# Attention with a spectral layer: value products for three key tiles at a time, and where the products with ones stand

### What does this kernel compute?

```python
# layer 0: x (2, 48, 48, 768), 12 heads of 64, S = 48 * 48 = 2304
qkv = (gn(x).reshape(B, S, dim) @ qkv_w + qkv_b).reshape(B, S, 3, nh, hd)
attn = einsum('bqc,bkc->bqk', q * scale, k)
attn = softmax(attn + rel_h[..., :, None] + rel_w[..., None, :], axis=-1)
x = x + (attn @ v) @ proj_w + proj_b
# layer 1: rfft2 of gn(x), two small complex layers with gelu and softshrink, irfft2
x = x + irfft2(mix(rfft2(gn(x))))
```

### What does the change do?

Value products are made for three slots at a time, after each third slot; the ring has five probability buffers. The products with ones move from slot 2 to slot 3 of a chunk, and behind that slot's other guests, so that they stand directly ahead of the value products. The moves of the sums and the inversion move one slot later.

```diff
 SLOTS = QC * KT
-NPB = 4
+NPB = 5
 NSB = 3
-WB = 2
+WB = 3
+SUM_SLOT = 3
...
-        for m in range(SLOTS):
-            if m % KT == 2 and n * QC + m // KT:
-                before = n * QC + m // KT - 1
-                slots[n][m][1].append(("sum", before // QC, before % QC))
...
+    for chunk in range(NP * QC - 1):
+        slots[(chunk + 1) // QC][(chunk + 1) % QC * KT + SUM_SLOT][1].append(("sum", chunk // QC, chunk % QC))
...
-SUM_SLOTS = [(4, 6, 10, 12, 14)] * LAST + [(3, 3, 3, 3, 3)]
+SUM_SLOTS = [(5, 7, 11, 13, 15)] * LAST + [(4, 4, 4, 4, 4)]
...
-INVERT_SLOT = [9] * LAST + [7]
+INVERT_SLOT = [10] * LAST + [8]
...
-                        if t == 2 and 0 < n * QC + c <= LAST * QC:
+                        if t == SUM_SLOT and 0 < n * QC + c <= LAST * QC:
                             copy_sum(n * QC + c - 1)
```

### Where does the old version spend its time?

One profiled execution on the slowest core, in us unless ns is written; L12 is line 12 of the kernel. 1 busy time (PEld: TensorE's weight loads), 2 busy tenths in 40 slices (PEclk: granted clock), 3 DMA queues, 4 the chain that ended last, 5 costly groups with the idle time before them and its releaser, 6 DMA issues. The chain is left out here.

```text
span 1999.0 us, 29415 instructions; the slowest of 8 cores (1968.4 to 1999.0 us)
## 1 busy us (share of the span) xinstructions
PE 1838.3 (92%) x10734; PEld 1267.0 (63%) x10734; DVE 1480.3 (74%) x1789; ACT 770.1 (39%) x1471; POOL 228.7 (11%) x383
## 2 busy tenths in 40 slices
PE   2999999989947999999999999999999999999977
PEld 1877777889934556565655655555655565566657
DVE  5756564558835889899988998798989987666624
ACT  1544443100003434444444444444444444555431
POOL 0000000000001121212121211112111111111100
PEclk9998999999977999999999999999999999999988
DMA  5355465754367573635354534444453436332123
GB/s 181 117 151 165 136 157 151 217 136 104 86 120 154 130 146 86 158 97 132 97 131 112 133 95 109 124 113 114 103 149 90 110 90 160 102 105 61 36 58 110
DMA packets 191431, 241.03 MB, mean 121 GB/s; under 512 B 28435, under 2 KB 179575, under 8 KB 189063
## 3 DMA queue, kind: packets, MB, share of 16 engines
q1 hardware_dynamic: 161304, 197.33, 39.1%
q0 software_dynamic: 15104, 34.47, 6.9%
q10 hardware_dynamic: 14880, 7.35, 1.4%
HBM read 170.77 MB, written 68.27 MB: 120 GB/s over the span
## 5 line engine op out<-in xcount | busy, mean ns | idle before, releaser
L1420 ACT ACTIVATE attend_prob<-attend_s 128x480 f32<-128x480 f32 (+1 forms) x1080 | 540.2, 553 | 683.0 <-PE attend_s L1336 681.8
L1455 DVE TENSOR_REDUCE attend_part_max<-attend_guest 128x1 f32<-128x768 f32 x540 | 507.9, 951 | 126.3 <-PE attend_guest L1232 124.9
L1487 DVE TENSOR_TENSOR attend_prob_sum<-attend_prob_sum,attend_prob 128x960 f32<-128x960 f32 (+1 forms) x480 | 538.2, 1121 | 29.7 <-ACT attend_prob L1420 25.2
L1308 PE MATMUL attend_sum<-attend_prob,attend_v 128*64 128x480 f32 (+1 forms) x2160 | 482.9, 569 | 0.0
L1335 PE MATMUL attend_s<-attend_q_block,attend_k_block 128*128 128x480 f32 (+1 forms) x1080 | 417.6, 387 | 70.1 <-DMA attend_v<-v_scratch 38.0
L1336 PE MATMUL attend_s<-attend_q_block,attend_k_block 113*128 113x480 f32 (+1 forms) x1080 | 406.5, 376 | 0.0
L1232 PEld LDWEIGHTS attend_guest<-attend_ka,attend_qa 128*128 128x128 f32 x1080 | 183.6, 190 | 184.0 <-issue 108.5
L1232 PE MATMUL attend_guest<-attend_ka,attend_qa 128*128 128x384 f32 x1080 | 299.7, 365 | 0.1
L1335 PEld LDWEIGHTS attend_s<-attend_q_block,attend_k_block 128*128 128x128 f32 x1080 | 205.9, 191 | 138.1 <-issue 73.0
L1308 PEld LDWEIGHTS attend_sum<-attend_prob,attend_v 128*64 128x64 f32 x2160 | 134.3, 137 | 219.8 <-issue 135.4
L1336 PEld LDWEIGHTS attend_s<-attend_q_block,attend_k_block 113*128 113x128 f32 x1080 | 206.8, 191 | 13.7
(11 more groups left out here) (149 smaller groups left out, 1277.7 us busy)
## 6 DMA issues: line engine op xcount, KB each, us to landing
attend_q_block<-row_logits_scratch SPq DMA_DIRECT2D x720, 30.0 KB
attend_k_block<-k_split_scratch SPq DMA_DIRECT2D x108, 192.0 KB, 3.8
attend_q_block<-q_split_scratch SPq DMA_DIRECT2D x48, 360.0 KB
q_split_scratch<-prepare_qk_split SPq DMA_DIRECT2D x24, 480.0 KB, 3.7
k_split_scratch<-prepare_qk_split SPq DMA_DIRECT2D x48, 240.0 KB, 3.3
attend_q_block<-q_split_scratch SPq DMA_DIRECT2D x48, 240.0 KB
row_logits_scratch<-prepare_row_split SPq DMA_DIRECT2D x72, 144.0 KB, 3.1
column_logits_scratch<-prepare_column_split SPq DMA_DIRECT2D x12, 864.0 KB, 9.8
```

What stands on the lines that cost most here:

```text
L1308: mm = nc.tensor.matmul(psO[s * D:(s + 1) * D, 0:QN[c]], v[:, key_tile(t), s * D:(s + 1) * D], prob[:, (n * SLOTS + m) % NPB, s, 0:QN[c]], ...
L1420: nc.scalar.activation(prob[:, (n * SLOTS + m) % NPB, s, 0:QN[c]], psS[(2 * m + s) % NSB][:, 0:QN[c]], ACT.Exp).then_inc(exped, 1)
L1455: nc.vector.tensor_reduce(part_max[:, half, t, j:j + 1], psG[g][:, :, 0:HN], mybir.AxisListType.XY, ALU.max).then_inc(guest_read, 1)
L1487: nc.vector.tensor_tensor(sums, sums, prob[:, buf, :, 0:QN[c]], ALU.add).then_inc(added, 1)
```

### How fast was the old version?

| core 1, stretch | TensorE busy | VectorE busy | ScalarE busy | clock granted to TensorE |
|---|---|---|---|---|
| whole span, 1999.0 us | 1838.3 us | 1480.3 us | 770.1 us | 0.97 |
| 600 to 1000 us | 380.33 us | 341.67 us | 172.56 us | 0.97 |
| 1000 to 1400 us | 389.36 us | 347.96 us | 179.07 us | 0.99 |
| 1400 to 1800 us | 389.18 us | 326.50 us | 188.14 us | 1.00 |

### What happened to the run time?

Change in run time: +2.5%.

The changed kernel takes 2044.55 to 2061.66 us; four executions of the kernel before in the same comparison have a median of 2004.84 us (1991.97 to 2023.02). The ratio is 1.0253, with a 95% interval of 1.0198 to 1.0308: slower by 2.5%. The profiled execution took 2044.55 us, 43.8 us more than that of the kernel before; its slowest core is core 5.

What follows compares the result with a forecast made beforehand. TensorE's order of products was taken to set the time in the five pairs with guest tiles, VectorE close behind. 2002 - 41 (switches) + 12 (burst waits) - 3 (row loads) gave about 1970 us, between 1952 and 1993.

Steps and rivals of the forecast that it cites:

- allowed 12 us for it: Bursts of three slots' units with only two guest banks: VectorE can't always follow, so new waits cost 12 us.
- VectorE's idle share: From 1000 to 1400 us VectorE idles 52 us and the gain asks for about 12, so on average it follows.
- The saving in switches: Around TensorE's value products: about 0.34 us saved per batch, 90 fewer batches, 31 us.
- the sums with ones stand alone today: Products with ones: moved in front of a batch, 29 of them save about 0.34 us each, 10 us.
- The step on the row loads: Row loads get a longer shortest distance, one batch always between, which may give back 3 of 31 us of waits.
- The strongest way to the other side: VectorE paces the bursts: 180 lose 0.25 us each, 45 us, no load gain, 2006 us; slower by over 1%: 0.05.
- the full 41 us of savings: Gross gain on TensorE: 31 us from fewer batches plus 10 us from the products with ones.

### Why was the prediction wrong?

- The main cause of the slowdown: TensorE waits for VectorE to free the two guest banks, which the units share in turn. Three slots' units come in one burst, after a batch of 2.6 us in which VectorE gets none; in the attention stage this costs 40.0 us (mean of eight cores, 1.0 to 41.0). With each maximum cut from about 0.95 to 0.55 us, by leaving out half of its columns, the changed kernel took 2002.02 us, 0.3% above the kernel before in place of 2.5%, and the waits vanished; the same cut in the kernel before gave 1989.99 against 1994.41 us. The prediction named this wait and allowed 12 us for it. That was the step that failed most: it looked at VectorE's idle share (52 of 400 us) and not at one burst. The rows it had could have priced it: four units need four maxima and the additions between them, about 1 us each, while TensorE puts the four units out in some 3 us and may be two ahead.
- The saving in switches, the time lost in going from one kind of product to another, was forecast at 0.34 us per batch from entry, batch and the unit behind, 31 us for 90 fewer batches, and 10 us more for the products with ones. This was nearly right for the batches. Measured, all switches together fell by 26.3 us; with halved maxima in both kernels they fell by 28.5, and with the row loads left out of both too by 30.3. Less some 3 us for the products with ones (the next point) that is 0.26 to 0.30 us per batch.
- The step "the sums with ones stand alone today" was wrong. In the kernel before they stood in slot 2, where a batch of two begins; on its timeline, 21 of the 29 moved ones were followed by value products already and 8 by a unit. The 10 us forecast for them were about 3 by the forecast's own rate (8 times 0.34). With a batch of three and the products left in slot 2, none of them stand in front of a batch; putting them there saved 9 us of switches in that order and brought as much in new waits for VectorE: 32.4 us without the move, 41.0 with it.
- The step on the row loads had the wrong sign. Always one batch between a load and its use was to give back 3 us; the waits for loads of all kinds grew by 14.6 us (on the slowest cores, those for row logits from 31.4 to 44.9) and the low clock and restarts by 10.4. The low clock stands largely behind such waits: TensorE was granted the lower of its two clock levels for 30.7 us of the attention stage before and 55.3 us after (means of eight cores), and 63 of the 71 such stretches after began during or right behind a wait for a load. With the batch of three alone the waits for loads of all kinds stayed level (38.1 against 36.6 us), so the added 13 us show up only together with the moved products; why, is not settled. By pairs of heads, the time that TensorE stood idle for row logits grew in the first (17.7 to 22.8 us, and 22.1 with the batch of three alone) and the last (3.8 to 8.1, and 5.0), hardly in between.
- The last pair, which has no units, was left out of the sum. ScalarE's copies of the row spectrum are now waited for there, 5.2 us on the slowest core. This came with the batch of three alone too (5.2 us); its cause was not tried.
- The strongest way to the other side that the prediction named was the mechanism that came true, VectorE setting the pace of the bursts for 45 us; slower by over 1% had been given a chance of 0.05. Its time of 2006 us was too low since it kept the full 41 us of savings and left loads and clock where they were. By the measured terms the sum is 2002 - 26 + 40 + 15 + 10 + 7, about 2048 us.
- That no third guest bank stands ready for the burst follows from size. A unit writes 768 float32 values per partition, as the maximum's row shows (128x768). The Trainium skill, page "PSUM — Partial Sum Buffer", section "Specifications (TRN2)", gives 8 banks of 512 such values per partition, so that each of the two guest banks of this kernel is a pair of them; an estimate from that page is four of eight for guests. The kernel gives three to the scores and one to the value products, which leaves none. No run here tried a third guest bank, or the units spread over the slots in another way.

### What carries over to other kernels?

When work is batched to save switches on one engine, look at what its neighbour gets in time: here a longer batch starves VectorE first and then overruns it, and VectorE's idle share of 13% over 400 us (52 us, in the kernel before) said nothing of it. Count, for one burst, how many results the producer puts out and how many buffers the consumer can free meanwhile; two buffers bore bursts of two slots and not of three. And before counting a gain from moving an instruction, read on the timeline what stands behind it today.

### What was not expected of the hardware?

A wait of TensorE can cost more than its own length, since the engine can run slower behind it. In the changed kernel's last pair it waits 2.70 us for row logits; of the score products that follow, the first few start mostly 0.22 us apart and the next eight 0.40 us:

```profile
1746.19 0.48 PE L1334 MATMUL attend_s<-attend_q_block,attend_k_block 128*128 128x480 f32 x1 [2.70 <-DMA attend_q_block<-row_logits_scratch]
1746.51 0.38 PE L1335 MATMUL attend_s<-attend_q_block,attend_k_block 113*128 113x480 f32 x1
...
1747.22 0.61 PE L1334 MATMUL attend_s<-attend_q_block,attend_k_block 128*128 128x480 f32 x1
1747.63 0.60 PE L1335 MATMUL attend_s<-attend_q_block,attend_k_block 113*128 113x480 f32 x1
1748.03 0.60 PE L1334 MATMUL attend_s<-attend_q_block,attend_k_block 128*128 128x480 f32 x1
```

The same core by stretches; the column behind the five engines' busy times is the granted clock:

```profile
1000.00:1400.00 400.00, 379.80 (x1766) 234.03 (x1766) 344.61 (x374) 175.71 (x350) 77.39 (x133) 0.98 0.48 115
1746.00:1752.00 6.00, 5.81 (x20) 3.63 (x22) 2.32 (x2) 3.32 (x6) 1.25 (x1) 0.72 0.46 122
...
1000.00:1015.00 15.00, 14.56 (x70) 8.65 (x70) 14.44 (x16) 6.57 (x14) 4.67 (x6) 1.00 0.28 74
```

480 columns in 0.40 us are 1.2 GHz, the lower of the two levels, and the clock granted from 1746 to 1752 us is 0.72. The eight products cost about 1.4 us more than at 0.22 each, half as much again as the wait. The Trainium skill, page "TensorE: Matmul & The Clock Gate", section "What's actually happening", calls the throttled state the default, which activity releases; this trace agrees, with 0.72 in the 6 us behind a wait and 1.00 from 1000 to 1015 us, where the engine was busy for 14.56 of 15 us.
